# Batch 6's second norm turned by TensorE in two halves, and new instruction orders on all engines

## The diff under test

Batch 6's second norm is no longer split in SBUF and transposed by DMA. TensorE transposes it in two halves of 256 tokens into PSUM banks 0 and 1 (`late_transposes`), ScalarE copies the high part from there into `x2T` (`late_hi`), and VectorE subtracts for the low part (`late_low`). `transpose_x2(6)`, `copy_hi(6)` and `x2_low(6)` leave the lists. `ffn(6, half)` waits for its own half alone. In addition the lists of all five engines and the table `BANKS` are laid out anew, from the first batch on, and some small tasks near the end change engine: batch 6's bias and sum of both halves are now on VectorE, batch 7's quarter 0 has its bias and quarter 1 its bias and sum on GpSimd, quarter 0 its second norm on VectorE, and pair 0's norm of y is on ScalarE. The lists are shown here for the end of the kernel alone; their earlier parts hold the same tasks in another order.

```diff
-        BIAS_6, RES_6 = [(bias_ok, 13), (bias_dve, 1)], [(res_dve, 1), (res_ok, 13)]
+        BIAS_6, RES_6 = [(bias_dve, 1), (bias_dve, 2)], [(res_dve, 1), (res_dve, 2)]
...
-        RES_POOL, RES_DVE = [2, 4, 6, 8, 10, 12, 13], [0, 0, 0, 0, 0, 0, 1]
+        RES_POOL, RES_DVE = [2, 4, 6, 8, 10, 12, 12], [0, 0, 0, 0, 0, 0, 2]
...
@@ sync
-            load_x1(6); store(3); transpose_x2(5); store(4); load_x1(7); transpose_x2(6); store(5); store(6)
-            store_last(0); store_last(1); store_last(2); store_last(3)
+            load_x1(4); transpose_x(7); store(1); transpose_x2(3); load_x1(5); transpose_x2(4); load_x1(6); store(2)
+            store(3); transpose_x2(5); load_x1(7); store(4); store(5); store(6); store_last(0); store_last(1)
+            store_last(2); store_last(3)
@@ tensor
             def ffn(b, half):
                 n = bank(f"F{half}", b, ffn_sb, 2 * b + half + 1)
-                pe.wait_ge(x2T_in, 32 * (b + 1))
+                if b < LAST - 1:
+                    pe.wait_ge(x2T_in, 32 * (b + 1))
+                else:
+                    pe.wait_ge(hi_sb, b + half + 1)
+                    pe.wait_ge(lo_sb, b + half + 1)
...
+            def late_transposes(half):
+
+                pe.wait_ge(masked, NT * B)
+                pe.wait_ge(xn2_ok, 2 * (LAST - 1) + half + 1)
+                for j in range(2):
+                    for k in range(KC):
+                        mm = pe.transpose(ps[:, half, j * D + k * P:j * D + (k + 1) * P], xn2[:, 2 * half + j, chunk(k)], ident)
+                mm.then_inc(x2T_ps, 1)
...
-            additions(7); scores(7, 1); out_projection(5, 1); ffn(4, 0); ffn(4, 1); outputs(7, 0); outputs(7, 1)
-            spin(3); out_projection(6, 0); head_averages(7, 0); out_projection(6, 1); head_averages(7, 1); spin(14)
-            ffn(5, 0); ffn(5, 1); spin(2); last_out(0); last_out(1); spin(10, Y + 1); last_out(2); last_out(3)
-            spin(3, Y + 1); last_transposes(0); ffn(6, 0); ffn(6, 1); last_transposes(1); last_ffn(0)
-            last_transposes(2); last_transposes(3); last_ffn(1); last_ffn(2); last_ffn(3)
+            out_projection(5, 0); additions(7); scores(7, 1); out_projection(5, 1); ffn(4, 0); outputs(7, 0)
+            ffn(4, 1); outputs(7, 1); out_projection(6, 0); out_projection(6, 1); spin(2); head_averages(7, 0)
+            spin(3); head_averages(7, 1); spin(16); ffn(5, 0); ffn(5, 1); late_transposes(0); late_transposes(1)
+            spin(4); last_out(0); last_out(1); ffn(6, 0); last_out(2); ffn(6, 1); last_out(3); spin(8, Y + 1)
+            last_transposes(0); last_transposes(1); last_ffn(0); last_ffn(1); last_transposes(2); last_transposes(3)
+            last_ffn(2); last_ffn(3)
@@ vector
+            def late_low(half):
+                dve.wait_ge(hi_sb, LAST + half)
+                if half == 0:
+                    dve.wait_ge(ffn_ps, 2 * (LAST - 1))
+                dve.tensor_tensor(x2T[:, 1, two(half), :, :].rearrange("p j k t -> p (j k t)"), ps[:, half, :],
+                                  x2T[:, 0, two(half), :, :].rearrange("p j k t -> p (j k t)"),
+                                  ALU.subtract).then_inc(lo_sb, 1)
...
-            y_low(6, 1); last_stats(1); gn_rows(7); residual(6, 0); residual(6, 1); gn_deviation(7); x2_low(5)
-            clip(4, 1); gn_variance(7); mean2(6, 0); residual(6, 2); residual(6, 3); mean2(6, 1)
-            last_affine_steps(); variance2(6); last_norm_y(0); scale_ffn(5, 0); last_y_low(0); scale_ffn(5, 1)
-            last_residual(0); last_residual(1); last_mean(0); last_mean(1); x2_low(6); last_y_low(1); clip(5, 0)
-            last_variance(0); clip(5, 1); last_residual(2); last_mean(2); last_shift(0); last_residual(3)
-            last_mean(3); last_variance(1); scale_ffn(6, 0); scale_ffn(6, 1); last_shift(1); last_low(0)
-            last_low(1); dve_bias(6, 1); clip(6, 0); clip(6, 1); dve_sum(6, 0); last_low(2); last_low(3)
-            last_scale(0); last_scale(1); last_bias(0); last_scale(2); last_scale(3); last_bias(2); last_bias(3)
-            last_clip(0); last_clip(1); last_clip(2); last_clip(3); last_sum(0); last_sum(1); last_sum(2)
-            last_sum(3)
+            scale_ffn(4, 1); last_stats(1); residual(6, 0); residual(6, 1); clip(4, 0); mean2(6, 0); gn_rows(7)
+            residual(6, 2); residual(6, 3); gn_deviation(7); x2_low(5); gn_variance(7); mean2(6, 1)
+            last_affine_steps(); variance2(6); clip(4, 1); last_y_low(0); scale_ffn(5, 0); scale_ffn(5, 1)
+            late_low(0); late_low(1); clip(5, 0); last_y_low(1); last_residual(0); last_residual(1); clip(5, 1)
+            last_mean(0); last_mean(1); last_residual(2); scale_ffn(6, 0); last_variance(0); last_mean(2)
+            scale_ffn(6, 1); last_residual(3); last_shift(0); dve_bias(6, 0); last_mean(3); last_norm(0)
+            dve_bias(6, 1); last_variance(1); clip(6, 0); last_low(0); last_low(1); dve_sum(6, 0); last_shift(1)
+            clip(6, 1); last_scale(0); dve_sum(6, 1); last_scale(1); last_low(2); last_low(3); last_clip(0)
+            last_clip(1); last_sum(0); last_scale(2); last_scale(3); last_bias(2); last_bias(3); last_clip(2)
+            last_clip(3); last_sum(2); last_sum(3)
@@ scalar
+            def late_hi(half):
+                act.wait_ge(x2T_ps, half + 1)
+                if half == 0:
+                    act.wait_ge(ffn_ps, 2 * (LAST - 1))
+                act.copy(x2T[:, 0, two(half), :, :].rearrange("p j k t -> p (j k t)"), ps[:, half, :]).then_inc(hi_sb, 1)
...
-            last_norm_y(1); norm2(6, 0); norm2(6, 1); copy_hi(6); last_high_y(1); last_square(0); last_square(1)
-            last_norm(0); last_square(2); last_square(3); last_norm(1); last_hi(0); last_hi(1); last_norm(2)
-            last_norm(3); last_hi(2); last_hi(3)
+            squares_x1(6, 1); last_norm_y(0); last_high_y(0); norm2(6, 0); norm2(6, 1); last_norm_y(1); late_hi(0)
+            late_hi(1); last_high_y(1); last_square(0); last_square(1); last_square(2); last_norm(1); last_square(3)
+            last_hi(0); last_hi(1); last_norm(2); last_norm(3); last_hi(2); last_hi(3)
@@ gpsimd
-            add_bias(4, 1); add_x1(4, 1); last_deviation_y(); deviation2(6); add_bias(5, 0); add_bias(5, 1)
-            last_deviation(0); add_x1(5, 0); add_x1(5, 1); last_deviation(1); add_bias(6, 0); add_x1(6, 1)
-            last_bias(1)
+            last_deviation_y(); deviation2(6); add_x1(4, 1); add_bias(5, 0); add_bias(5, 1); add_x1(5, 0)
+            add_x1(5, 1); last_deviation(0); last_deviation(1); last_bias(0); last_bias(1); last_sum(1)
```

More of the change, by code:

```diff
@@ L467, in last_out @@
                 pe.wait_ge(masked, NT * B)
+                if t < 2:
+                    pe.wait_ge(lo_sb, LAST + t)
                 pe.wait_ge(yl_sb, 2 * LAST + t // 2 + 1)
@@ L549, in _ @@
[L549 to L558, removed]
@@ new lines, in _ @@
+            project_v(1, 0); project_q(1, 0); project_q(1, 1); outputs(0, 0); project_k(1, 1); project_v(1, 1)
+            k_transposes(1, 0); outputs(0, 1); scores(1, 0); k_transposes(1, 1); project_v(2, 0)
+            head_averages(0, 0); additions(1); project_k(2, 0); head_averages(0, 1); project_q(2, 0); scores(1, 1)
+            project_k(2, 1); outputs(1, 0); project_q(2, 1); outputs(1, 1); k_transposes(2, 0); scores(2, 0)
+            k_transposes(2, 1); project_v(2, 1); project_q(3, 0); project_q(3, 1); head_averages(1, 0)
@@ new lines, in _ @@
+            out_projection(0, 0); scores(2, 1); additions(2); project_k(3, 0); head_averages(1, 1); project_k(3, 1)
+            out_projection(0, 1); outputs(2, 0); scores(3, 0); k_transposes(3, 0); project_k(4, 0); outputs(2, 1)
+            k_transposes(3, 1); project_v(3, 0); project_v(3, 1); head_averages(2, 0); project_k(4, 1); additions(3)
+            scores(3, 1); head_averages(2, 1); project_q(4, 0); k_transposes(4, 0); outputs(3, 0); outputs(3, 1)
+            k_transposes(4, 1); out_projection(1, 0); project_v(4, 0); project_v(4, 1); out_projection(1, 1)
@@ new lines, in _ @@
+            project_q(4, 1); project_k(5, 0); scores(4, 0); ffn(0, 0); head_averages(3, 0); ffn(0, 1)
+            out_projection(2, 0); additions(4); out_projection(2, 1); head_averages(3, 1); project_q(5, 0)
+            scores(4, 1); project_k(5, 1); project_q(5, 1); outputs(4, 0); k_transposes(5, 0); outputs(4, 1)
+            project_v(5, 0); k_transposes(5, 1); scores(5, 0); project_v(5, 1); project_k(6, 0); project_k(6, 1)
+            ffn(1, 0); additions(5); head_averages(4, 0); k_transposes(6, 0); ffn(1, 1); head_averages(4, 1)
@@ new lines, in _ @@
+            out_projection(3, 0); scores(5, 1); project_v(6, 0); out_projection(3, 1); outputs(5, 0)
+            project_q(6, 0); outputs(5, 1); project_q(6, 1); project_v(6, 1); ffn(2, 0); scores(6, 0)
+            k_transposes(6, 1); ffn(2, 1); out_projection(4, 0); out_projection(4, 1); head_averages(5, 0)
```

(47 more changed lines are left out.)

113 lines of the change are left out of this document (32 added, 81 removed), and 24 rows, old and new, of the table BANKS.

## What the kernel has to compute

```python
def attn(x, Wq, Wk, Wv, Wo, gn_weight, gn_bias):      # x: (8, 512, 256)
    qT, kT, vT = proj(Wq), proj(Wk), proj(Wv)          # 8 heads of 32
    # step over the 512 tokens: S = g * S + k v^T ; y = S q, g fixed for each head
    out = (out - mean) * rsqrt(var + EPS)              # over tokens and channels of a head
    out = out.reshape(B, L, D) * gn_weight + gn_bias
    return out @ Wo.T

def ffn(x, weights, scale, bias):
    w = (weights >= 0.0) * 2.0 - 1.0
    return clip(einsum('bsi,oi->bso', x, w) * scale + bias, -100, 100)

x = x + attn(layernorm(x), ...)
x = x + ffn(layernorm(x), ...)
```

## Baseline

| | before |
|---|---|
| median of 3 runs | 205.81 us (205.52 to 206.53) |
| the profiled execution, its own time | 205.72 us |
| its span in the profile | 203.7 us |
| granted TensorE clock, mean | 0.988 |
| PE busy | 175.2 us (86%) |
| DVE busy | 167.5 us (82%) |
| ACT busy | 139.4 us (68%) |
| POOL busy | 85.0 us (42%) |
| chain that ended last | PE 58%, DVE 17%, DMA 9%, issue 5%, ACT 5%, POOL 3% |

### Profiler output for the unedited kernel

One profiled execution on the slowest core, in us unless ns is written; L12 is line 12 of the kernel. 1 busy time (PEld: TensorE's weight loads), 2 busy tenths in 40 slices (PEclk: granted clock), 3 DMA queues, 4 the chain that ended last, 5 costly groups with the idle time before them and its releaser, 6 DMA issues.

```text
span 203.7 us, 6808 instructions
## 1 busy us (share of the span) xinstructions
PE 175.2 (86%) x2659; PEld 128.0 (63%) x2659; DVE 167.5 (82%) x425; ACT 139.4 (68%) x354; POOL 85.0 (42%) x137
## 2 busy tenths in 40 slices
PE   0189999999997999999999999999996878887550
PEld 0155784866774787877768777867685766554330
DVE  2696686698589599779889997989997999968694
ACT  2287777988972297998929982946687188695530
POOL 2200706438450200650366535429622578474740
PEclk9999999999999999999999999999999999999995
DMA  5995081848308007014022259341268716485314
GB/s 158 347 283 191 5 281 49 193 123 86 106 5 206 3 0 101 12 21 85 3 55 55 52 134 250 37 94 63 55 54 267 122 28 209 87 227 98 110 45 161
DMA packets 42943, 22.72 MB, mean 112 GB/s; under 512 B 28192, under 2 KB 42272, under 8 KB 42912
## 3 DMA queue, kind: packets, MB, share of 16 engines
q1 hardware_dynamic: 42912, 22.29, 45.1%
HBM read 11.27 MB, written 4.19 MB: 76 GB/s over the span
## 4 chain that ended last, share of the span: by engine, by line
PE 58%; DVE 17%; DMA 9%; issue 5%; ACT 5%; POOL 3%; SPq 1%; DVEq 0%; POOLq 0%; ACTq 0%
PE ps L328 18%; PE ps L345 8%; PE ps L429 7%; PE ps L369 6%; PE ps L402 5%; PE ps L443 4%; PE ps L410 3%; DMA x<-x 3%; PE ps L356 2%; DMA x2T<-x2t 2%; DMA wn<-wq 2%; PE ps L383 2%; DMA xT<-xt 2%; DVE x L662 1%; DVE probs L606 1%
## 5 line engine op out<-in xcount | busy, mean ns | idle before, releaser
L328 PE MATMUL ps<-xT,w16T 128*128 128x512 f16 x192 | 46.8, 388 | 1.4 <-DMA xT<-xt 1.1
L606 DVE TENSOR_TENSOR probs<-ps,sq 128x1024 f32<-128x1024 f32 x32 | 38.5, 1218 | 5.3 <-PE ps L369 5.3
L328 PEld LDWEIGHTS ps<-xT,w16T 128*128 128x128 f16 x192 | 18.1, 100 | 20.9 <-issue 3.6
L1205 POOL TENSOR_TENSOR res<-f,x 128x512 f32<-128x512 f32 x13 | 17.7, 1369 | 14.5 <-DVE f L691 14.5
L345 PE MATMUL ps<-w16T,xT 128*128 128x256 f16 x192 | 23.4, 273 | 0.0
L345 PEld LDWEIGHTS ps<-w16T,xT 128*128 128x128 f16 x192 | 18.6, 99 | 3.6 <-DVE x L662 0.2
L1200 POOL TENSOR_TENSOR f<-f,rows_f 128x512 f32<-128x512 f32 x13 | 16.8, 1298 | 7.9 <-DVE f L686 7.9
L1039 ACT ACTIVATE yn<-y,gbias,gscale 128x512 f32<-128x512 f32 x14 | 11.0, 809 | 11.6 <-POOL gbias L1189 11.6
L369 PE MATMUL ps<-qT,kT 32*128 32x128 f32 x512 | 18.8, 283 | 0.0
L402 PE MATMUL ps<-probs,v 128*32 128x128 f32 x512 | 17.3, 275 | 0.7 <-issue 0.7
L1161 POOL TENSOR_SCALAR ve<-sqr 128x4 f32<-128x4 f32 x7 | 1.4, 194 | 38.5 <-ACT unread L980 38.4
(11 more groups left out here) (150 smaller groups left out, 391.9 us busy)
## 6 DMA issues: line engine op xcount, KB each, us to landing
x<-x SPq DMA_DIRECT2D x8, 512.0 KB, 4.9
xs<-x SPq DMA_DIRECT2D x7, 512.0 KB, 3.7
res_out<-res SPq DMA_DIRECT2D x7, 512.0 KB, 4.2
xs<-x SPq DMA_DIRECT2D x2, 256.0 KB, 3.1
dq<-decay_q SPq DMA_DIRECT2D x1, 512.0 KB, 6.1
dk<-decay_k SPq DMA_DIRECT2D x1, 512.0 KB, 6.9
res_out<-res SPq DMA_DIRECT2D x4, 128.0 KB, 1.8
wn<-wq SPq DMA_DIRECT2D x1, 256.0 KB, 4.6
```

Of the source, the lines that this page charges most:

```text
L328: mm = pe.matmul(ps[:, n, :], w16T[m][:, pw, k, chunk(g)], xT[b % 2][:, px, :, k, :], start=(k == 0 and i == 0), stop=(k == KC - 1 and i = ...
L606: dve.tensor_tensor(probs[c][:, :, :, :], ps[:, 0:HG, at:at + D].rearrange("p h (g t) -> p h g t", g=KC), causal.rearrange("p (a e t) -> p ...
L1205: pool.tensor_tensor(res[b % 2][:, two(half), :], f[:, two(half), :], x1[b % 3][:, two(half), :], ALU.add).then_inc(res_ok, 1)
```

## Expected

TensorE and VectorE nearly full until about 180 us, then latency through batch 7, VectorE ending the chain; -1.8 - 0.7 - 1.2 + 0.7 + 1.2 = -1.8 us gives 204.0 us, between 201.3 and 207.3.

## On the chip

The kernel now needs 2.8% less time.

The changed kernel takes 199.94 us (median of 4 runs, 199.16 to 200.46) against 205.67 us for the kernel before in the same comparison; the ratio is 0.9724, with a 95% interval of 0.966 to 0.979. In a second comparison it took 200.44 us, ratio 0.9719 (0.9625 to 0.981). The forecast was 204.0 us, and the low end of its range was 201.3 us. In the second comparison the kernel before ran between 202.47 and 207.71 us, and 11 of its 19 runs count as slow; against the median of the 8 fast ones, 204.35 us, the changed kernel takes 0.981.

What follows compares the result with a forecast made beforehand.

Steps and rivals of the forecast that it cites:

- The norm of y: Path through batch 7's norm of y: the forecast's sum gave it no term of its own.
- The feared cost: Load of batch 7's x1 starts later, its releasing sum now behind batch 6's deviation on GpSimd; should land at about the old time.
- the strongest way to slower: The sum releasing x1's load slips over 4 us, residuals wait in full, the body gains nothing: about 207.3 us.
- The body's 1.2 us: Of TensorE's 5.8 us idle between 140 and 180 us, the new order was given 1.2 us of gain.
- Before 140 us TensorE is full, and a new order can give nothing: Before 140 us: TensorE is full, so a new order of the same work gains nothing.
- -1.8 us for the linear layer that leaves the path: Batch 6's linear layer, 1.76 us between batch 7's norm and its transpositions, moves ahead among the output projections: 1.8 us gained.
- -0.7 us for two scale steps: Scale steps of quarters 0 and 1 move from behind the last low parts to in front of them: 0.7 us gained.
- +0.7 us for one more bias: VectorE gets batch 6's other bias: 0.7 us lost.
- +1.2 us for a later residual: Batch 7's first residual follows the late low parts and y's low part, so quarter 2's residual starts about 1.2 us later.

## Afterwards

### Why the prediction was too high

The forecast had the right direction and missed the size: 1.8 us of gain against 5.7 us measured. The main cause of the measured outcome is the new order of the lists, which removed waits in three places: 2.3 us in the body, the stretch from batch 0's first V projection to batch 7's last head average (154.10 to 151.84 us), 1.4 us on the path through batch 7's norm of y (3.54 to 2.14 us), and 0.9 us in the tail, from there to the last sum (21.86 to 20.94 us). The start and the last store were 0.35 and 0.37 us shorter, which no run ties to the change. The old body with the new tail took 202.08 us and the new body with the old tail 202.97 us, with the gain of each part in its own stretch. Two terms of the forecast failed: the norm of y, which it left out, and the body, which it took at half its size. The transposition of batch 6's second norm by TensorE gained nothing as long as the order was the old one.

**The norm of y: left out of the sum; this step failed.** The forecast saw that batch 4's sum now comes later on GpSimd, and read it as a cost alone, a later load of x1. It is foremost a gain: batch 4's clip and sum (0.42 us on VectorE, 1.28 us on GpSimd) stood in front of two tiny steps, the variance and the power for batch 7's norm of y, 0.15 and 0.72 us, that the whole of batch 7 waits for. With them put back in the changed kernel the stretch grew from 2.14 to 3.64 us, and the kernel took 201.42 us (0.988 of the kernel before, against 0.972 for the change in another comparison).

The feared cost did not come either. The sum that frees the buffer ended at 177.9 us, as against 177.8 us, and the forecast expected the load to land at about its old time. It landed about 1.9 us earlier. Its entry in the SyncE queue now stands ahead of the store of batch 4, and it took 3.9 us from issue to landing against 5.4 us. Before, batch 7's first residual waited 1.48 us for it; after, it did not wait. No run exchanged these two entries alone. With the old 5.4 us the load would have landed some 0.5 us after the residual's start (an estimate from 177.95 + 5.42 against 182.86 us), so a part of the gain may hang on this exchange. With the load on time, the strongest way to slower, residuals that wait in full for the load, did not occur.

**The body's 1.2 us: too small; this term failed too.** It was taken as a share of 5.8 us of idle time of TensorE between 140 and 180 us. In the body, TensorE's idle time behind 140 us fell by 3.2 us (5.11 to 1.95 us), its busy time grew by 0.9 us, and 2.3 us are the difference. Five traces with the old body, two of them with a small exchange in it, idled 4.5 to 5.5 us there, five with the new body 1.9 to 2.1 us. Gone are TensorE's waits for the transposed second norms of batches 3 and 4 (1.23 and 1.13 us) and those ahead of batch 6's and batch 7's second outputs (0.28 and 0.44 us); the waits ahead of the head averages stayed (1.8 and 1.9 us in all). The old body with the new tail took 155.06 us for this stretch, the new body with the old tail 151.19 us, so the gain belongs to the body's order. Which of its moves carry it is open. Moving the low parts of batches 3 and 4 ahead in the kernel before failed: the first wait went, the wait ahead of batch 6's outputs grew from 0.28 to 1.76 us, and the stretch stayed at 154.11 us.

**"Before 140 us TensorE is full, and a new order can give nothing": right in its number by luck, wrong in its reason.** TensorE's idle time up to 140 us is the same in the changed kernel (1.19 and 1.21 us), but only since other waits came in for one that left. From 60 to 80 us TensorE was busy for 18.87 of 20 us, with one wait of 1.13 us for batch 4's transposed x. The transposition stood in the SyncE queue behind a load of x for batch 7, whose buffer GpSimd freed only at 60.4 us, while its own operand was complete at 57.6 us. With these two entries exchanged in the kernel before, and nothing else, the wait went and no other came in its place: the body took 153.05 us, 1.05 us shorter than in the kernel before and 2.0 us shorter than the old body in the run that, like this one, came to its first V projection 1.7 us sooner (the new body in such a run: 152.35 us, 2.7 us shorter). One order of the body spreads by about 1 us, and the time, 203.80 us, is 0.988 of the kernel before (0.980 to 0.997) but only 0.3% below the median of its faster runs, 204.35 us. So a new order can give something there; how much is not settled.

The Trainium skill, in "DMA: Bandwidth & Descriptors", section "DMA Transpose (X-bar)", states that the plain DMA transpose is issued by Sync or Scalar only. This case's trace agrees as far as it goes: all DMA transpositions were issued on SPq, the same ordered list as every load and store, and that is how a load could hold one up.

**The tail: right in its sign, near in size.** Forecast were -1.8 us for the linear layer that leaves the path, -0.7 us for two scale steps, +0.7 us for one more bias, +1.2 us for a later residual, in all -0.6 us; measured -0.9 us. Quarter 2's residual came 9.4 us behind the bias of the norm of y instead of 8.5 us, so that the +1.2 us was +0.9 us. The forecast credited this to the turn taking a DMA out of the last 15 us, and the runs narrow that down. The turn alone, in the old order, gave nothing: tail 21.90 us against 21.86 us, and 1.0075 of the time (1.002 to 1.013), for the old order had its linear layer late enough to find the operands there. The new orders with the transposition by DMA and the linear layer behind the last output projection had a tail of 23.68 us, 2.74 us longer than the changed kernel's: its scale steps held batch 7 up on VectorE, and up to 1.1 us of it, an estimate, is a granted clock of 0.50 behind a standstill of TensorE, which the changed kernel does not have there. By DMA the operands could not have been there at 182.8 us, where the changed kernel runs the linear layer: in that variant VectorE finished their low part only at 182.48 us, ahead of a transposition of about 3 us. The turn is what allowed the move, and the move is what gives the time.

### What to carry to other kernels

Before calling an engine full, look at every stretch of its span, and at the release time of each entry of a shared DMA queue: here an entry whose semaphore came late held up a transposition that was ready, and a load behind a store landed late; an exchange costs nothing. On the last batch's path, look for a large task in front of a tiny one on which everything waits; moving the large one behind it was worth 1.5 us here, though the sum that moved also frees a buffer; check that the load that waits for this buffer does not take over as the last wait. A lower latency (the turn by TensorE) was worth nothing here until the consumer moved forward, so price the pair, and expect a single move on a full engine to turn one wait into another.

### What the runs showed of the hardware that was not expected

One and the same kernel begins in two ways. Its first six projection matmuls, released at about the same time, took 2.72 us in some profiled executions and 1.46 us in others, and the first V projection came 12.07 or 10.37 us behind TensorE's first transposition (the changed kernel, in its two traces). The timeline of TensorE, first for the changed kernel's first trace, then for its second:

```profile
13.83 2.72 PE L328 MATMUL ps<-xT,w16T 128*128 128x512 f16 x6 [0.31 <-DVE xT L593]
```

```profile
14.55 1.46 PE L328 MATMUL ps<-xT,w16T 128*128 128x512 f16 x6 [0.73 <-DVE xT L593]
```

The granted clock of the stretches around them reads 1.00 in both traces, so the rows do not show a lower level where the matmuls are slow; why they are slow is open. The short start was seen in three of ten traces, of three kernels whose lists are the same as the others' up to there. The 1.7 us are 0.8% of the kernel, as much as some of the effects sought. The Trainium skill, in "TensorE: Matmul & The Clock Gate", section "What's actually happening", states that the number of cold matmuls, those at the lower clock, at the start of one kernel varies from run to run. The two traces agree that the start varies, by 1.26 us on six matmuls; the lower clock itself is not in their rows.

The same DMA transposition of batch 6 by the old tail was ready in time in two traces and held the linear layer up by 0.68 us in two others, with a measured 4.87 us from issue to landing in both of these.

The load of batch 7's x1 (512 KB) took 5.2 to 5.7 us from issue to landing in the five traces in which it was issued 0.4 us behind a store of the same size, and 3.5 to 4.3 us in the five in which it stood ahead of it. In the first five batch 7's first residual waited 1.2 to 1.7 us for it, in the others not at all.

In the changed kernel with the transposition by DMA put back, TensorE idled 2.75 us up to 184.62 us; its granted clock then read 0.50 from about 186 to 189 us, and four spins took 1.91 instead of 1.03 us.
